# An adaptive-norm feed-forward kernel on eight cores: conditioning picked and applied by halves, bias picked on ScalarE, idle matmuls moved, first sum of squares moved ahead of quad 1

## The chip, the cores and the metric

The kernel runs on the eight NeuronCores of one Trainium2 chip. Cores 0 to 3 are one die, 4 to 7 the other. Each core has TensorE (PE: matmuls, with its weight loads, PEld, listed apart), VectorE (DVE), ScalarE (ACT), GpSimd (POOL) and SyncE (SP), which run their own instruction streams and meet at semaphores. The metric is device microseconds of the slowest core, the median of several runs.

## What is computed

Per core four of the 32 batch rows of x (64 x 512 each, so 256 rows of 512). The reference, cut down:

```python
w = weights[subjects]; b = bias[subjects]          # 8 subjects, 64x64 weights each
y = einsum('bct,bcd->bdt', x, w) + b[:, :, None]   # conditioning
def ternary(w):                                    # groups of 64 along a row, in bf16
    scale = clip(mean(abs(wg)), 1e-8, None)
    return clip(round(wg / scale), -1, 1) * scale
h = einsum('bsd,hd->bsh', y, ternary(W_fc))        # 512 -> 2048
h = square(relu(h))
hn = h * rsqrt(mean(square(h)) + eps)
out = x + einsum('bsh,dh->bsd', hn, ternary(W_proj))   # 2048 -> 512
```

## The kernel before

Every core handles its own 256 rows and all the weights. The order of every engine's work is written out by hand; semaphores carry the dependences. What comes in: `small_sb` (subject numbers, bias table, conditioning weights of all eight subjects) and `x_sb` by SP's queue, and the two weight matrices as ten chunks into `w_raw` by GpSimd's queue. Chunks 0, 1 and 2 are one, one and two quarters of quad 0 of W_fc (a quad is 512 hidden units); chunks 3 to 5 are its quads 1 to 3; chunks 6 to 9 are the quads of W_proj.

Conditioning comes first. VectorE makes one-hot rows of the subject numbers (`onehot8` L382, `onehot` L386), picks the bias by a multiplication (`bias_rhs`, L390), picks the 64x64 weights by two multiplications (`cond_mul`, L397, one for each half m of the 256 rows) and one reduction over both halves (`cond_sel`, L401). ScalarE copies that into the block-diagonal `cond_w` (L272, two copies of both halves). TensorE runs 12 matmuls on a zero tile whose results nobody reads (`idle`, L564), adds the bias to PSUM `y_ps` (L579), 5 more idle matmuls, then `y_product` (L570) for bank 0 (tiles 0 and 1, both halves) and bank 1.

Each chunk c of weights then goes the same way: `absolute(c)` on VectorE (L328), `means(c)` on TensorE (L511, group means by a block matrix), `half(c)` (L334), `mask(c)` (L342), `ternary(c)` (L349; it also needs `sign(c)` of ScalarE, L241) and `scale(c)` (L354) on VectorE, and `widen(c)` on ScalarE (L246, to 32 bits in `wt`). For W_fc `first_product(c)` follows on TensorE (L526); it needs `y_hi` (ScalarE L278) and `y_lo` (VectorE L406, `y_low`). When a quad q is complete, ScalarE makes `relu(q)` (L252), `square(q)` (L259, `h`) and `high(q)` (L262), VectorE `low(q)` (L359), and TensorE `squares(q)` (L537, the sum of squares as a product of `h` with itself). `projection(c)` (L549) is the second product. The end is: diagonal and row sum of `gram_ps` (L488, L491, L494), a power on GpSimd, and `x_sb` plus the scaled `acc_ps` (L500), stored in two halves (L216).

TensorE's order around quad 0 and 1 is: `means(2)`, `first_product(0)`, `first_product(1)`, `means(3)`, `first_product(2)`, 2 idle, `means(4)`, 6 idle, `means(5)`, `first_product(3)`, `means(6)`, `first_product(4)`, `squares(0)`, `means(7)`, `first_product(5)`, `squares(1)`, `means(8)`, `projection(6)` and so on.

Of the kernel before, what the change touches and what calls it, by code (L numbers as in the profile page):

```python
# [11 lines left out]
F32 = mybir.dt.float32  # L12
# [4 lines left out]
ALU = mybir.AluOpType  # L17
# [4 lines left out]
P = 128  # L22
GROUP = 64
TILES = 4
# [39 lines left out]
def build_adaln_ffn(nc, small, x, w_all, out):  # L64
# [10 lines left out]
    with ExitStack() as ctx:  # L75
# [6 lines left out]
        def sem(name):  # L82
            return ctx.enter_context(nc.semaphore(name))
# [58 lines left out]
        dve_consts = sem("dve_consts")  # L142
        act_ready = sem("act_ready")
        bias_step = sem("bias_step")
        cond_step = sem("cond_step")
        y_mm = sem("y_mm")
        y_hi_ready = sem("y_hi_ready")
# [87 lines left out]
        @block.scalar  # L235
        def _(act):
            def sign(c):
                act.wait_ge(w_in[c], 16)
                if c >= G_BUFS:
                    act.wait_ge(widened, c - G_BUFS + 1)  # L240
                nc.scalar.activation(part(w_tern, c), raw(c), ACT.Sign).then_inc(sign_ready, 1)  # L241

            def widen(c):
                act.wait_ge(scaled, c + 1)
                wait_wt_free(act, c)
                nc.scalar.copy(final_of(c), part(w_tern, c)).then_inc(widened, 1)  # L246

            def relu(q):
                act.wait_ge(z_mm, 4 * q + 4)
                if q > 0:  # L250
                    act.wait_ge(h_hi_ready, q)
                nc.scalar.activation(z_relu[:, :], z_ps[:, q % 2, :], ACT.Relu).then_inc(relu_done, 1)  # L252

            def relu_tiles():
                return z_relu[:, :].rearrange("p (j r) -> p j r", j=4)

            def square(q):
                act.wait_ge(relu_done, q + 1)
                nc.scalar.activation(h[:, q, :, :], relu_tiles(), ACT.Square).then_inc(h_ready, 1)  # L259

            def high(q):
                nc.scalar.activation(h_hi[:, q, :, :], relu_tiles(), ACT.Square).then_inc(h_hi_ready, 1)  # L262

            act.wait_ge(dve_consts, 2)
            nc.scalar.copy(act_first[:, :], ones8[:, 0:1]).then_inc(act_ready, 1)

            act.wait_ge(dve_consts, 3)
            act.wait_ge(cond_step, 6)
            for b in range(2):  # L270
                rows = slice(b * C, (b + 1) * C)
                nc.scalar.copy(cond_w[rows, :, b * C:(b + 1) * C], cond_sel[rows, :, :]).then_inc(cond_step, 1)  # L272
            sign(0)
            sign(1)
            for bank in range(2):
                act.wait_ge(y_mm, bank + 1)
                cols = slice(bank * 512, (bank + 1) * 512)
                nc.scalar.copy(y_hi[:, 2 * bank:2 * bank + 2, :].rearrange("p t r -> p (t r)"),  # L278
                               y_ps[:, cols]).then_inc(y_hi_ready, 1)
            widen(0)  # L280
            sign(2)
            widen(1)
            sign(3)
            widen(2)
            sign(4)
            relu(0)

            widen(3)
            sign(5)
            square(0)  # L290

            widen(4)
            sign(6)
            high(0)
            relu(1)

            widen(5)
            sign(7)
            square(1)
            high(1)  # L300

            widen(6)
            sign(8)
            relu(2)
            square(2)

            widen(7)
            sign(9)
            high(2)

            widen(8)
            relu(3)
            square(3)
            high(3)

            for j in (0, 2):
                act.wait_ge(scaled, LAST + 1 + j // 2)
                cols = slice(j * 512, (j + 1) * 512)
                nc.scalar.copy(final_of(LAST)[:, cols], part(w_tern, LAST)[:, cols]).then_inc(widened, 1)

        @block.vector
        def _(dve):
            def absolute(c):
                dve.wait_ge(w_in[c], 16)
                if c >= A_BUFS:
                    dve.wait_ge(mean_mm, c - A_BUFS + 1)
                    dve.wait_ge(mask_ready, c - A_BUFS + 1)
                nc.vector.tensor_scalar(part(w_abs, c).bitcast(I16), raw(c).bitcast(I16), 0x7FFF, None,  # L328
                                        ALU.bitwise_and).then_inc(abs_ready, 1)

            def half(c):
                dve.wait_ge(mean_mm, c + 1)
                n = width(c)
                nc.vector.tensor_scalar(w_half[:, c, 0:n], mean_ps[:, 0:n], HALF_FLOOR, None,  # L334
                                        ALU.max).then_inc(half_ready, 1)
# [15 lines left out]
            def scale(c):  # L351
                dve.wait_ge(tern_ready, c + 1)
                t = tiled(part(w_tern, c))
                nc.vector.tensor_tensor(t, t, half_of(c), ALU.mult).then_inc(scaled, 1)  # L354

            def low(q):
# [19 lines left out]
            nc.vector.tensor_scalar(diag[:, :], col_i[:, :], row_f[:, 0:1], None, ALU.is_equal  # L376
                                    ).then_inc(dve_consts, 1)

            dve.wait_ge(small_in, 16)  # L380
            nc.vector.tensor_copy(itok_f[:, :], small_sb[:, 0:MT]).then_inc(cond_step, 1)
            nc.vector.tensor_scalar(onehot8[:, :], small_sb[0:N_SUBJ, S_BATCH:S_SIDE], row_f[0:N_SUBJ, 0:1],  # L382
                                    None, ALU.is_equal).then_inc(bias_step, 1)
            dve.wait_ge(cond_step, 1)
            for m in range(MT):
                nc.vector.tensor_scalar(onehot[:, m, :], col_i[:, 0:N_SUBJ], itok_f[:, m:m + 1], None,  # L386
                                        ALU.is_equal).then_inc(cond_step, 1)
            dve.wait_ge(bias_step, 1)
            shape = [N_SUBJ, B, C]
            nc.vector.tensor_tensor(bias_rhs[:, :, :], onehot8[:, :].unsqueeze(2).to_broadcast(shape),  # L390
                                    small_sb[0:N_SUBJ, S_SIDE:S_COND].bitcast(F32).unsqueeze(1).to_broadcast(
                                        shape), ALU.mult).then_inc(bias_step, 1)
            dve.wait_ge(cond_step, 3)
            shape = [P, C, N_SUBJ]
            cond = small_sb[:, S_COND:].bitcast(F32).rearrange("p (d n) -> p d n", n=N_SUBJ)
            for m in range(MT):
                nc.vector.tensor_tensor(cond_mul[:, m, :, :], cond,  # L397
                                        onehot[:, m, :].unsqueeze(1).to_broadcast(shape),
                                        ALU.mult).then_inc(cond_step, 1)
            dve.wait_ge(cond_step, 5)  # L400
            nc.vector.tensor_reduce(cond_sel[:, :, :], cond_mul[:, :, :, :], AX.X, ALU.add).then_inc(cond_step, 1)  # L401
            def y_low(bank):
                dve.wait_ge(y_hi_ready, bank + 1)
                cols = slice(bank * 512, (bank + 1) * 512)
                tiles = slice(2 * bank, 2 * bank + 2)
                nc.vector.tensor_tensor(y_lo[:, tiles, :].rearrange("p t r -> p (t r)"), y_ps[:, cols],  # L406
                                        y_hi[:, tiles, :].rearrange("p t r -> p (t r)").bitcast(F32),
                                        ALU.subtract).then_inc(y_lo_ready, 1)

            absolute(0)  # L410
            absolute(1)
            half(0)
            mask(0)
            ternary(0)
            scale(0)
            y_low(0)
            half(1)
            y_low(1)
            mask(1)
            absolute(2)  # L420
# [83 lines left out]
        def _(pe):  # L504
# [57 lines left out]
            def idle(n):  # L562
                for _ in range(n):
                    nc.tensor.matmul(warm_ps, warm[:, 0:P], warm[:, :], start=True, stop=True)  # L564

            def y_product(bank):
                for t in (2 * bank, 2 * bank + 1):
                    for m in range(MT):
                        col = t * ROWS + m * P
                        mm = nc.tensor.matmul(y_ps[:, col:col + P], x_sb[:, m, t * P:(t + 1) * P],  # L570
                                              cond_w[:, m, :], start=False, stop=(t % 2 == 1 and m == MT - 1))
                mm.then_inc(y_mm, 1)

            pe.wait_ge(dve_consts, 1)
            idle(12)
            pe.wait_ge(bias_step, 2)
            pe.wait_ge(dve_consts, 2)
            for bank in range(2):
                nc.tensor.matmul(y_ps[:, bank * 512:(bank + 1) * 512], ones8[:, :],  # L579
                                 bias_rhs[:, :, :].rearrange("n b c -> n (b c)").unsqueeze(1).to_broadcast(  # L580
                                     [N_SUBJ, 2, ROWS]), start=True, stop=False)
            idle(5)
            pe.wait_ge(x_in, 16)
            pe.wait_ge(cond_step, 8)
            y_product(0)
            pe.wait_ge(dve_consts, 8)
            means(0)
            y_product(1)
            means(1)
            idle(3)  # L590
            means(2)
            first_product(0)
            first_product(1)
            means(3)
            first_product(2)
            idle(2)
            means(4)
            idle(6)

            means(5)  # L600
            first_product(3)
# [1 line left out]
            means(6)  # L603
            first_product(4)

            squares(0)
            means(7)
            first_product(5)

# [86 lines left out]
```

## Time and profile before

| what | value |
|---|---|
| time, median of 3 runs | 69.16 us (69.09 to 69.21) |
| the profiled execution's own time | 69.12 us |
| its span, slowest core (core 7) | 67.0 us (all cores 66.5 to 67.0) |
| TensorE busy with matmuls | 58.1 us (87%) |
| VectorE busy | 53.8 us (80%) |
| ScalarE busy | 44.2 us (66%) |
| GpSimd busy | 6.9 us (10%) |

The span is counted from a core's first instruction to its last. What is not in it, 2.12 us, lies around the program. Busy shares are averages over a start in which engines wait for each other, a middle, and an end in which TensorE alone works; the chain of waits and the timelines tell which of them sets the pace where.
### The profile page before, as it was taken

The numbers are of one execution on the slowest core, as the hardware profiler recorded it, in microseconds if no ns is written. First come the engines' busy times: TensorE is split into PE (matmuls) and PEld (weight loads), VectorE is DVE, ScalarE is ACT, GpSimd is POOL, SyncE is SP. The second block draws the span as 40 slices with busy tenths as digits, with TensorE's granted clock in tenths as the row PEclk, the third lists the DMA queues.
The fourth block names the chain that finished last, engine by engine and source line by source line (L and its number), as shares of the span: only waits on it lengthen the run. The fifth ranks groups of instructions, "written<-read, shape, count | busy, mean of one in ns | idle before, by whom it ended". The sixth has DMA issues, their size and how long they took to land.

```text
span 67.0 us, 924 instructions; the slowest of 8 cores (66.5 to 67.0 us)
## 1 busy us (share of the span) xinstructions
PE 58.1 (87%) x344; PEld 43.8 (65%) x344; DVE 53.8 (80%) x84; ACT 44.2 (66%) x39; POOL 6.9 (10%) x18
## 2 busy tenths in 40 slices
PE   2999999529669699999999999999999999999700
PEld 1333369229439136987999899878588988998400
DVE  4569604999969999999999999999999999642430
ACT  5300643847697679989999999999999996000000
POOL 3999300000000000000000000000000000004000
PEclk9999999999999999999999999999999999999999
DMA  0899999999999999995000000000000000000043
GB/s 0 204 226 186 171 153 139 154 174 157 149 142 191 169 181 164 183 186 83 0 0 0 10 0 0 0 0 0 0 0 0 0 0 0 0 10 0 0 182 131
DMA packets 2148, 5.60 MB, mean 84 GB/s; under 512 B 224, under 2 KB 480, under 8 KB 2144
## 3 DMA queue, kind: packets, MB, share of 16 engines
q0 software_dynamic: 1440, 4.19, 40.1%
q1 hardware_dynamic: 704, 1.35, 7.3%
q8 instruction: 3, 0.05, 0.3%
q14 instruction: 1, 0.01, 0.1%
HBM read 9.21 MB, written 0.52 MB: 145 GB/s over the span
## 4 chain that ended last, share of the span: by engine, by line
PE 72%; DVE 17%; issue 5%; DVEq 1%
PE acc_ps L549 21%; PE z_ps L526 17%; PE gram_ps L537 11%; PE acc_ps L564 10%; PE mean_ps L511 9%; DVE w_mask L342 4%; DVE w_abs L328 4%; PE z_ps L579 3%; DVE w_tern L354 3%; DVE w_half L334 2%; DVE w_tern L349 1%; PE z_ps L570 1%; DVE y_lo L406 1%; DVE x_sb L500 1%; DVEq L75 1%
## 5 line engine op out<-in xcount | busy, mean ns | idle before, releaser
L526 PE MATMUL z_ps<-y_hi,wt 128*128 128x256 f32 x64 | 16.4, 295 | 0.6 <-ACT wt L246 0.6
L246 ACT CAST wt<-w_tern 128x2048 fp32r<-128x2048 bf16 (+2 forms) x9 | 13.7, 1518 | 3.4 <-DVE w_tern L354 3.4
L241 ACT ACTIVATE w_tern<-w_raw 128x2048 bf16<-128x2048 bf16 (+2 forms) x10 | 15.5, 1564 | 0.0
L526 PE MATMUL z_ps<-y_lo,wt 128*128 128x256 f32 x64 | 15.5, 282 | 0.0
L526 PEld LDWEIGHTS z_ps<-y_hi,wt 128*128 128x128 f32 x64 | 12.2, 190 | 1.7 <-ACT wt L246 1.3
L549 PE MATMUL acc_ps<-wt,h_hi 128*128 128x512 f32 x32 | 13.1, 408 | 0.0
L549 PE MATMUL acc_ps<-wt,h_lo 128*128 128x512 f32 x32 | 12.5, 391 | 0.0
L526 PEld LDWEIGHTS z_ps<-y_lo,wt 128*128 128x128 f32 x64 | 12.2, 191 | 0.1
L511 PE MATMUL mean_ps<-w_abs,block_mean 128*128 128x512 bf16 (+2 forms) x40 | 8.6, 338 | 3.3 <-DVE w_abs L328 3.2
L564 PE MATMUL acc_ps<-warm 128*128 128x512 bf16 x28 | 9.4, 488 | 1.2 <-DVE warm L362 1.2
L342 DVE TENSOR_TENSOR w_mask<-w_abs,w_half 128x2048 bf16<-128x2048 bf16 (+2 forms) x10 | 10.1, 1006 | 0.1
L349 DVE TENSOR_TENSOR w_tern<-w_tern,w_mask 128x2048 bf16<-128x2048 bf16 (+2 forms) x9 | 8.9, 987 | 0.3
L354 DVE TENSOR_TENSOR w_tern<-w_tern,w_half 128x2048 bf16<-128x2048 bf16 (+2 forms) x9 | 8.9, 985 | 0.2
L334 DVE TENSOR_SCALAR w_half<-mean_ps 128x512 bf16<-128x512 f32 (+2 forms) x10 | 5.8, 579 | 3.1 <-PE mean_ps L511 3.1
L511 PEld LDWEIGHTS mean_ps<-w_abs,block_mean 128*128 128x128 bf16 x40 | 3.3, 98 | 7.1 <-DVE w_abs L328 5.1
L537 PE MATMUL gram_ps<-h 128*128 128x128 f32 x64 | 7.8, 275 | 0.0
L537 PEld LDWEIGHTS gram_ps<-h 128*128 128x128 f32 x64 | 7.6, 192 | 0.2
L549 PEld LDWEIGHTS acc_ps<-wt,h_hi 128*128 128x128 f32 x32 | 6.0, 188 | 1.4
L564 PEld LDWEIGHTS acc_ps<-warm 128*128 128x128 bf16 x28 | 3.0, 118 | 5.9 <-issue 3.5
L549 PEld LDWEIGHTS acc_ps<-wt,h_lo 128*128 128x128 f32 x32 | 6.0, 188 | 1.2
L328 DVE TENSOR_SCALAR w_abs<-w_raw 128x2048 int16<-128x2048 int16 (+2 forms) x10 | 5.8, 579 | 0.5 <-DMA w_raw<-w_all 0.5
L233 POOL TENSOR_TENSOR rinv<-ms_eps,minus_half 128x2 f32<-128x2 f32 x1 | 0.7, 717 | 53.5 <-DVE ms_eps L494 53.5
(44 smaller groups left out, 48.8 us busy)
## 6 DMA issues: line engine op xcount, KB each, us to landing
w_raw<-w_all POOLq DMA_DIRECT2D x7, 512.0 KB, 18.1
x_sb<-x SPq DMA_DIRECT2D x1, 512.0 KB, 5.3
out<-x_sb SPq DMA_DIRECT2D x2, 256.0 KB, 2.3
small_sb<-small SPq DMA_DIRECT2D x1, 291.0 KB, 3.1
w_raw<-w_all POOLq DMA_DIRECT2D x2, 128.0 KB, 5.9
w_raw<-w_all POOLq DMA_DIRECT2D x1, 256.0 KB, 6.8
```

The source lines that it names most:

```text
L241: nc.scalar.activation(part(w_tern, c), raw(c), ACT.Sign).then_inc(sign_ready, 1)
L246: nc.scalar.copy(final_of(c), part(w_tern, c)).then_inc(widened, 1)
L328: nc.vector.tensor_scalar(part(w_abs, c).bitcast(I16), raw(c).bitcast(I16), 0x7FFF, None, ALU.bitwise_and).then_inc(abs_ready, 1)
L334: nc.vector.tensor_scalar(w_half[:, c, 0:n], mean_ps[:, 0:n], HALF_FLOOR, None, ALU.max).then_inc(half_ready, 1)
L342: nc.vector.tensor_tensor(tiled(part(w_mask, c)), tiled(part(w_abs, c)), half_of(c), ALU.is_gt).then_inc(mask_ready, 1)
L349: nc.vector.tensor_tensor(t, t, part(w_mask, c), ALU.mult).then_inc(tern_ready, 1)
L354: nc.vector.tensor_tensor(t, t, half_of(c), ALU.mult).then_inc(scaled, 1)
L511: mm = nc.tensor.matmul(mean_ps[:, 0:n], block_mean[:, :], tiled(part(w_abs, c))[:, t, :], start=(t == 0), stop=(t == TILES - 1))
L526: mm = nc.tensor.matmul(z_ps[:, q % 2, j * ROWS:(j + 1) * ROWS], fc_stationary(q, j, t), y[:, t, :], start=(t == 0 and y is y_hi), stop=(t ...
L537: mm = nc.tensor.matmul(gram_ps[:, m, :], of_rows, of_rows, start=(q == 0 and j == 0 and m == 0), stop=(q == NQ - 1 and j == 3 and m == MT ...
L549: mm = nc.tensor.matmul(acc_ps[:, m, :], h_part[:, q, j, rows], tiled(final_of(c))[:, j, :], start=(q == 0 and j == 0 and h_part is h_hi), ...
L564: nc.tensor.matmul(warm_ps, warm[:, 0:P], warm[:, :], start=True, stop=True)
```

## The change

Four edits. The conditioning weights are multiplied and reduced half by half on VectorE, copied half by half on ScalarE, and `y_product` now takes a half m over all four tiles, so that both banks of `y_ps` are complete only in its second call. The bias is picked by four ScalarE activations (`Copy` with a scale per partition) instead of one VectorE multiplication. Of the idle matmuls 12 and 5 in front become 9 and none, 3 become 4, two are added ahead of `means(3)`, and 6 ahead of `means(5)` become 2. `square(0)` on ScalarE moves from behind `sign(5)` to right behind `relu(0)`, and `squares(0)` on TensorE from behind `first_product(4)` to right behind `means(4)`. On VectorE `half(0)` is put ahead of `absolute(1)`, and `half(1)` ahead of `y_low(0)`.

```diff
--- before.py
+++ after.py
@@ -142,6 +142,9 @@
         dve_consts = sem("dve_consts")
         act_ready = sem("act_ready")
         bias_step = sem("bias_step")
+        onehot8_ready = sem("onehot8_ready")
+        picked = sem("picked")
+        cond_ready = sem("cond_ready")
         cond_step = sem("cond_step")
         y_mm = sem("y_mm")
         y_hi_ready = sem("y_hi_ready")
@@ -265,11 +268,19 @@
             act.wait_ge(dve_consts, 2)
             nc.scalar.copy(act_first[:, :], ones8[:, 0:1]).then_inc(act_ready, 1)
 
+            act.wait_ge(small_in, 16)
+            act.wait_ge(onehot8_ready, 1)
+            for b in range(B):
+                nc.scalar.activation(bias_rhs[:, b, :], small_sb[0:N_SUBJ, S_SIDE:S_COND].bitcast(F32), ACT.Copy,
+                                     scale=onehot8[:, b:b + 1]).then_inc(bias_step, 1)
+
             act.wait_ge(dve_consts, 3)
-            act.wait_ge(cond_step, 6)
-            for b in range(2):
-                rows = slice(b * C, (b + 1) * C)
-                nc.scalar.copy(cond_w[rows, :, b * C:(b + 1) * C], cond_sel[rows, :, :]).then_inc(cond_step, 1)
+            for m in range(MT):
+                act.wait_ge(picked, m + 1)
+                for b in range(2):
+                    rows = slice(b * C, (b + 1) * C)
+                    nc.scalar.copy(cond_w[rows, m, b * C:(b + 1) * C],
+                                   cond_sel[rows, m, :]).then_inc(cond_ready, 1)
             sign(0)
             sign(1)
             for bank in range(2):
@@ -284,10 +295,10 @@
             widen(2)
             sign(4)
             relu(0)
+            square(0)
 
             widen(3)
             sign(5)
-            square(0)
 
             widen(4)
             sign(6)
@@ -376,29 +387,25 @@
             nc.vector.tensor_scalar(diag[:, :], col_i[:, :], row_f[:, 0:1], None, ALU.is_equal
                                     ).then_inc(dve_consts, 1)
 
-
             dve.wait_ge(small_in, 16)
             nc.vector.tensor_copy(itok_f[:, :], small_sb[:, 0:MT]).then_inc(cond_step, 1)
             nc.vector.tensor_scalar(onehot8[:, :], small_sb[0:N_SUBJ, S_BATCH:S_SIDE], row_f[0:N_SUBJ, 0:1],
-                                    None, ALU.is_equal).then_inc(bias_step, 1)
+                                    None, ALU.is_equal).then_inc(onehot8_ready, 1)
             dve.wait_ge(cond_step, 1)
             for m in range(MT):
                 nc.vector.tensor_scalar(onehot[:, m, :], col_i[:, 0:N_SUBJ], itok_f[:, m:m + 1], None,
                                         ALU.is_equal).then_inc(cond_step, 1)
-            dve.wait_ge(bias_step, 1)
-            shape = [N_SUBJ, B, C]
-            nc.vector.tensor_tensor(bias_rhs[:, :, :], onehot8[:, :].unsqueeze(2).to_broadcast(shape),
-                                    small_sb[0:N_SUBJ, S_SIDE:S_COND].bitcast(F32).unsqueeze(1).to_broadcast(
-                                        shape), ALU.mult).then_inc(bias_step, 1)
-            dve.wait_ge(cond_step, 3)
             shape = [P, C, N_SUBJ]
             cond = small_sb[:, S_COND:].bitcast(F32).rearrange("p (d n) -> p d n", n=N_SUBJ)
             for m in range(MT):
+                dve.wait_ge(cond_step, 3 + m)
                 nc.vector.tensor_tensor(cond_mul[:, m, :, :], cond,
                                         onehot[:, m, :].unsqueeze(1).to_broadcast(shape),
                                         ALU.mult).then_inc(cond_step, 1)
-            dve.wait_ge(cond_step, 5)
-            nc.vector.tensor_reduce(cond_sel[:, :, :], cond_mul[:, :, :, :], AX.X, ALU.add).then_inc(cond_step, 1)
+                dve.wait_ge(cond_step, 4 + m)
+                nc.vector.tensor_reduce(cond_sel[:, m, :], cond_mul[:, m, :, :], AX.X, ALU.add
+                                        ).then_inc(picked, 1)
+
             def y_low(bank):
                 dve.wait_ge(y_hi_ready, bank + 1)
                 cols = slice(bank * 512, (bank + 1) * 512)
@@ -408,13 +415,13 @@
                                         ALU.subtract).then_inc(y_lo_ready, 1)
 
             absolute(0)
+            half(0)
             absolute(1)
-            half(0)
             mask(0)
             ternary(0)
             scale(0)
+            half(1)
             y_low(0)
-            half(1)
             y_low(1)
             mask(1)
             absolute(2)
@@ -563,39 +570,40 @@
                 for _ in range(n):
                     nc.tensor.matmul(warm_ps, warm[:, 0:P], warm[:, :], start=True, stop=True)
 
-            def y_product(bank):
-                for t in (2 * bank, 2 * bank + 1):
-                    for m in range(MT):
-                        col = t * ROWS + m * P
-                        mm = nc.tensor.matmul(y_ps[:, col:col + P], x_sb[:, m, t * P:(t + 1) * P],
-                                              cond_w[:, m, :], start=False, stop=(t % 2 == 1 and m == MT - 1))
-                mm.then_inc(y_mm, 1)
+            def y_product(m):
+                pe.wait_ge(cond_ready, 2 * (m + 1))
+                for t in range(TILES):
+                    col = t * ROWS + m * P
+                    mm = nc.tensor.matmul(y_ps[:, col:col + P], x_sb[:, m, t * P:(t + 1) * P], cond_w[:, m, :],
+                                          start=False, stop=(t % 2 == 1 and m == MT - 1))
+                    if t % 2 == 1 and m == MT - 1:
+                        mm.then_inc(y_mm, 1)
 
             pe.wait_ge(dve_consts, 1)
-            idle(12)
-            pe.wait_ge(bias_step, 2)
+            idle(9)
+            pe.wait_ge(bias_step, B)
             pe.wait_ge(dve_consts, 2)
             for bank in range(2):
                 nc.tensor.matmul(y_ps[:, bank * 512:(bank + 1) * 512], ones8[:, :],
                                  bias_rhs[:, :, :].rearrange("n b c -> n (b c)").unsqueeze(1).to_broadcast(
                                      [N_SUBJ, 2, ROWS]), start=True, stop=False)
-            idle(5)
             pe.wait_ge(x_in, 16)
-            pe.wait_ge(cond_step, 8)
             y_product(0)
             pe.wait_ge(dve_consts, 8)
             means(0)
             y_product(1)
             means(1)
-            idle(3)
+            idle(4)
             means(2)
             first_product(0)
             first_product(1)
+            idle(2)
             means(3)
             first_product(2)
             idle(2)
             means(4)
-            idle(6)
+            squares(0)
+            idle(2)
 
             means(5)
             first_product(3)
@@ -603,7 +611,6 @@
             means(6)
             first_product(4)
 
-            squares(0)
             means(7)
             first_product(5)
```

TensorE's stream at the front (`warm` is the idle matmul, `z_ps<-bias_rhs` the bias, `z_ps<-cond_w,x_sb` the `y_product`, `mean_ps` the `means`). Before:

```order
L564 MATMUL acc_ps<-warm 128x512 [waits dve_consts]
L564 MATMUL acc_ps<-warm 128x512 x11
L579 MATMUL z_ps<-bias_rhs,ones 128x512 [waits dve_consts,bias_step]
L579 MATMUL z_ps<-bias_rhs,ones 128x512
L564 MATMUL acc_ps<-warm 128x512 x5
L570 MATMUL z_ps<-cond_w,x_sb 128x128 [waits cond_step,x_in]
L570 MATMUL z_ps<-cond_w,x_sb 128x128 x3
L511 MATMUL mean_ps<-w_abs,block_mean 128x128 [waits abs_ready,dve_consts]
```

The same place after the change:

```order
L571 MATMUL acc_ps<-warm 128x512 [waits dve_consts]
L571 MATMUL acc_ps<-warm 128x512 x8
L587 MATMUL z_ps<-bias_rhs,ones 128x512 [waits dve_consts,bias_step]
L587 MATMUL z_ps<-bias_rhs,ones 128x512
L577 MATMUL z_ps<-cond_w,x_sb 128x128 [waits cond_ready,x_in]
L577 MATMUL z_ps<-cond_w,x_sb 128x128 x3
L518 MATMUL mean_ps<-w_abs,block_mean 128x128 [waits abs_ready,dve_consts]
```

The five idle matmuls between the bias and the first `y_product` are gone, as are three in front of the bias.

ScalarE's stream from the end of quad 0 (`z_relu` is `relu`, `h` is `square`, `wt` is `widen`, `w_tern<-w_raw` is `sign`). Before:

```order
L252 ACTIVATE z_relu<-z_ps 128x1024 [waits z_mm]
L246 CAST wt<-w_tern 128x2048 [waits scaled]
L241 ACTIVATE w_tern<-w_raw 128x2048 [waits widened,w_in5]
L259 ACTIVATE h<-z_relu 128x1024 [waits relu_done]
L246 CAST wt<-w_tern 128x2048 [waits scaled]
```

The same place after the change:

```order
L255 ACTIVATE z_relu<-z_ps 128x1024 [waits z_mm]
L262 ACTIVATE h<-z_relu 128x1024 [waits relu_done]
L249 CAST wt<-w_tern 128x2048 [waits scaled]
L244 ACTIVATE w_tern<-w_raw 128x2048 [waits widened,w_in5]
L249 CAST wt<-w_tern 128x2048 [waits scaled]
```

The square of quad 0 has moved up past one `widen` and one `sign`.

TensorE's stream from `means(4)` after the change (`gram_ps` is `squares`):

```order
L518 MATMUL mean_ps<-w_abs,block_mean 128x512 x3
L544 MATMUL gram_ps<-h 128x128 [waits h_ready]
L544 MATMUL gram_ps<-h 128x128 x7
L571 MATMUL acc_ps<-warm 128x512 x2
L518 MATMUL mean_ps<-w_abs,block_mean 128x512 [waits half_ready,abs_ready]
```

Before, six idle matmuls stood in the place of the eight of `squares(0)` and two idle ones.

## Rows read from the trace of the kernel before

**Rows 1.** Spans and granted clock of all cores

```profile
core 0: 66.8 us, clock 0.964
...
core 7: 67.0 us, clock 1.000
```

**Rows 2.** Chain that ended last, core 7: start, length (us), what

```profile
6.50 2.08 PE z_ps L579 x4
...
26.29 3.82 PE z_ps L526 x32
...
34.98 1.79 PE gram_ps L537 x16
36.76 0.86 PE mean_ps L511 x4
```

**Rows 3.** Timeline, core 0, TensorE: start, length (us), instruction

```profile
1.20 4.13 PE L564 MATMUL acc_ps<-warm 128*128 128x512 bf16 x12 [1.20 <-DVE warm L362]
5.39 1.98 PE L579 MATMUL z_ps<-bias_rhs,ones 8*128 8x512 f32 x4
7.30 1.25 PE L564 MATMUL acc_ps<-warm 128*128 128x512 bf16 x5
8.65 1.13 PE L570 MATMUL z_ps<-cond_w,x_sb 128*128 128x128 f32 x8
9.62 0.39 PE L511 MATMUL mean_ps<-w_abs,block_mean 128*128 128x128 bf16 x4
...
13.83 0.68 PE L511 MATMUL mean_ps<-w_abs,block_mean 128*128 128x256 bf16 x4 [2.01 <-DVE w_abs L328]
...
17.70 1.04 PE L511 MATMUL mean_ps<-w_abs,block_mean 128*128 128x512 bf16 x4
```

**Rows 4.** Timeline, core 0, VectorE and ScalarE

```profile
2.03 0.19 ACT L266 COPY act_first<-ones 8x1 f32<-8x1 f32 x1
...
4.53 0.21 DVE L382 TENSOR_SCALAR onehot<-small_sb,row_f 8x4 f32<-8x4 int32 x1
...
5.27 1.27 DVE L397 TENSOR_TENSOR cond_mul<-small_sb,onehot 128x512 f32<-128x512 f32 x2
...
7.71 0.50 DVE L328 TENSOR_SCALAR w_abs<-w_raw 128x512 int16<-128x512 int16 x2
7.89 0.62 ACT L272 COPY cond_w<-cond_sel 64x128 f32<-64x128 f32 x2 [5.67 <-DVE cond_sel L401]
...
10.04 0.29 DVE L334 TENSOR_SCALAR w_half<-mean_ps 128x128 bf16<-128x128 f32 x1 [1.83 <-PE mean_ps L511]
...
18.78 0.69 DVE L334 TENSOR_SCALAR w_half<-mean_ps 128x512 bf16<-128x512 f32 x1 [1.16 <-PE mean_ps L511]
```

**Rows 5.** One stretch of core 7: PE, PEld, DVE, ACT, POOL busy, clock, DMA

```profile
25.00:58.00 33.00, 32.91 (x217) 28.41 (x217) 32.56 (x38) 30.88 (x24) 0.00 (x0) 1.00 0.19 33
```

**Rows 6.** The same view, one stretch of core 0

```profile
14.00:18.00 4.00, 4.00 (x22) 3.79 (x21) 3.52 (x7) 2.77 (x3) 0.00 (x0) 0.57 1.08 170
```

**Rows 7.** Timeline, core 7, all engines

```profile
10.91 0.29 DVE L334 TENSOR_SCALAR w_half<-mean_ps 128x128 bf16<-128x128 f32 x1 [2.58 <-PE mean_ps L511]
...
18.96 0.69 DVE L334 TENSOR_SCALAR w_half<-mean_ps 128x512 bf16<-128x512 f32 x1 [0.53 <-PE mean_ps L511]
...
21.78 1.02 ACT L252 ACTIVATE z_relu<-z_ps 128x1024 f32<-128x1024 f32 x1 [0.46 <-PE z_ps L526]
...
23.70 1.46 PE L564 MATMUL acc_ps<-warm 128*128 128x512 bf16 x6
...
23.94 1.90 ACT L246 CAST wt<-w_tern 128x2048 fp32r<-128x2048 bf16 x1 [1.14 <-DVE w_tern L354]
...
27.56 1.04 ACT L259 ACTIVATE h<-z_relu 128x1024 f32<-128x1024 f32 x1
...
34.56 1.89 ACT L246 CAST wt<-w_tern 128x2048 fp32r<-128x2048 bf16 x1
```

**Rows 8.** Timeline, core 4, ScalarE: `sign(3)`

```profile
15.55 1.91 ACT L241 ACTIVATE w_tern<-w_raw 128x2048 bf16<-128x2048 bf16 x1 [0.43 <-DMA w_raw<-w_all]
```

## The prediction, made before the changed kernel had run

> **What bounds the kernel now.** I read the list of cores first, then the chain of waits, then the timelines of two cores side by side. The cores end within half a microsecond of each other, core 0 at 66.8 us and core 7 at 67.0 [rows 1], so a change helps only as far as it helps all of them. In the chain of core 7 (what released what, backwards from the end) the reader is to see three stretches: TensorE with idle matmuls, bias and conditioning at the front; VectorE from the first `half` on; TensorE again from `first_product(3)` at 26.29 to the end [rows 2].
>
> The front: on core 0 TensorE ran 12 idle matmuls, the bias at 5.39, 5 idle ones at 7.30, `y_product` at 8.65, `means(0)` at 9.62 [rows 3], and only then could VectorE do `half(0)`, at 10.04, for which it had stood idle 1.83 us [rows 4]. On core 7 it was later, bias 6.50 and `half(0)` at 10.91 [rows 2, 7].
>
> But core 0 did not end 0.9 us earlier. TensorE had nothing to do for 2.01 us before `means(2)` at 13.83 [rows 3], and in the stretch from 14 to 18 its granted clock was 0.57, mostly the 1.2 GHz level [rows 6], where core 7 shows 1.000 over its whole span [rows 1]. So `means(3)` ended late and VectorE waited 1.16 us for it before `half(3)` at 18.78; on core 7 that was 18.96 [rows 4, 7]. From `half(3)` to the end both cores need the same: 66.8 - 18.78 = 48.02 and 67.0 - 18.96 = 48.04. **Two questions decide the time:** when `half(3)` starts on the worst core, and what the 48.0 becomes.
>
> In the 33 us from 25 to 58 on core 7 TensorE is busy 32.91 and VectorE 32.56 [rows 5]. Both are full. TensorE can be relieved only by as much as VectorE and ScalarE run ahead of it.
>
> **The front, step by step, on core 0.** `onehot8` is there at 4.53 + 0.21 = 4.74 [rows 4]. Then four activations of 8x64 on ScalarE. No such row exists. The nearest below is the copy of 8x1, 0.19 us; above, the copy of 64x128, two in 0.62, 0.31 each [rows 4]. Four cost 0.76 to 1.24; the shape lies between, nearer the longer row once a scale per partition is read, and I take 1.05. The bias is ready at 5.8 and TensorE starts it at 5.85, 0.46 later than before; the nine idle matmuls are done before. (The Trainium skill, ScalarE: Activation LUTs, What ACT_TABLE_LOAD costs, gives 186 ns plus 0.833 ns per element, 93 ns more for a per-partition operand, and 93 ns of overlap between neighbours; an estimate from that page is 1.05 us for the four, so the sum would be the same by it.)
>
> The bias passes take 7.30 - 5.39 = 1.91 [rows 3] and end at 7.76. The five idle matmuls are gone, and the first half of `cond_w` is not late: before, both halves took VectorE from 5.27 to 7.89, when ScalarE could copy [rows 4], so one half is there at 5.27 + 1.31 = 6.6 and copied by 7.2; the second by 8.51 as before at the latest, and wanted at 9.0. `y_product(0)` starts at 7.8 instead of 8.65, **0.85 earlier**, `means(0)` at 8.77, `half(0)` at 9.19. Now `absolute(1)` stands between `half(0)` and `mask(0)`; it used to lie in VectorE's wait. Two of them take 0.50 and one about 0.29, so it adds 0.21 [rows 4]. `mask(0)` is 0.64 earlier. Both `y_hi` copies now follow the second `y_product`, near 9.96; VectorE has `mask(0)` to `half(1)` to do until about 11.0, which hides the first. If it did not, `y_low(0)` and all behind it on VectorE would be late by some 0.1. `half(1)` against `y_low(0)` is only an exchange.
>
> So `means(2)` comes at 13.2. Behind `first_product(1)` there are now two idle matmuls ahead of `means(3)`. Five took 1.25 at the high level [rows 3], so two are about 0.44 there and twice that, 0.87, at 1.2 GHz. On core 7 they vanish in the wait for `absolute(3)` (VectorE's own wait there was 0.53 [rows 7]). On core 0 TensorE was the late one, and they lie on the path. `means(3)` is then between 0.64 - 0.44 = 0.20 earlier and 0.87 - 0.64 = 0.23 later if the clock's fall moves along with the work; if it stays where it was in time, more of `first_product(0)` runs at 2.4 GHz and up to 0.64 is kept. I take **0.3 earlier** for `half(3)`, from -0.23 to +0.64. On core 7, with the bias starting at 5.3 but partly at 1.2 GHz (`half(0)` at about 9.3, 1.6 earlier, less 0.21), it is 1.4 earlier. The weights must be there: the latest `sign(3)`, on core 4, waited for its transfer until 15.55 [rows 8], and neither `widen(2)` nor `absolute(3)` is pulled ahead of that by more than ScalarE's own slack.
>
> **The middle.** On core 7 `relu(0)` ends at 22.80 and ScalarE then idles 1.14 before `widen(3)` at 23.94; `square(0)` takes 1.04 [rows 7] and fits in that hole: 22.84 to 23.88. It costs nothing; on a core whose hole is gone it would delay `widen(3)` by up to 1.04. `squares(0)` starts at 23.92, where six idle matmuls stood from 23.70 [rows 7], lasts 1.79 [rows 2] to 25.71, two idle ones end at 26.14, `means(5)` adds 0.86 [rows 2]: `first_product(3)` starts at 27.0 instead of 26.29, 0.72 later. Against that, 1.79 is gone behind `first_product(4)`: **1.07 net**. What is late next? `first_product(5)` would start at 37.62 - 1.07 = 36.55 (36.76 + 0.86 = 37.62 before [rows 2]), and `widen(5)` ends at 34.56 + 1.89 = 36.45 [rows 7]: a margin of 0.1. So the 1.07 is kept whole, and a hair more would not have been.
>
> **The sum.** Core 0: half(3) at 18.48, plus 48.02 - 1.07, is 65.43. Core 7: 67.0 - 1.4 - 1.07 = 64.5. The slowest core is one of those whose clock falls, 65.4, and with the 2.12 us around the span 67.5 us. The profiled 69.12 is 0.04 below the median of 69.16, which I neglect.
>
> **Rivals.** (A) The forecast, 67.2 to 67.9. (B) The front comes through whole: the clock does not fall before `means(3)`, or falls early enough. For it: core 7 shows that it can stay at 1.000. Against: the pause before `means(2)` stays about 2 us. Then `half(3)` is 0.64 to 1.4 earlier: 69.16 - 1.07 - 0.64 = 67.4 down to 66.7; where it is told from A, 66.6 to 67.2. (C) The front gives nothing on the worst core, because the two idle matmuls run at 1.2 GHz ahead of `means(3)`: 69.16 - 1.07 = 68.1, up to 68.3. (D) The middle gives nothing, because the margin of 0.1 is used up by a VectorE or ScalarE that did not come ahead: 69.16 - 0.3 = 68.8. Against it: these engines' work itself is unchanged and full. (E) The edits do nothing together: front as in C and middle as in D, 69.1 to 69.3. (F) Slower, by one mechanism: TensorE now stands still on core 0 from the ninth idle matmul at about 4.7 to 5.85, and the clock is low in the conditioning. At 1.2 GHz the bias takes 1.91 more, both `y_product`s and the means between up to 1.2 more; `half(0)` would be 3.1 - 0.85 = 2.3 later and the time 69.16 + 2.3 + 0.2 - 1.07 = 70.6. It decides once `half(3)` is over 1.07 later than now. Against it: nine matmuls in a row before it, and core 7 had its clock up after 5.3 us of them. The Trainium skill (TensorE: Matmul & The Clock Gate, HAM oscillation — how this bites in real kernels) says that long idle gaps of TensorE drop its clock and that the work behind them then starts cold; rows 6 show that for the pause of 2.01 us, and no row shows it for one of 1.2.
>
> **How the numbers follow.** A 0.47, B 0.18, C 0.16, D 0.08, E 0.05, F 0.06. The prediction is A's, 67.5 us. To leave out no more than 2 in 10 the range takes in B and C and the near side of D: 66.7 to 68.5. A measurement here tells about 0.2%, 0.14 us, from no change: faster takes A to D, 0.89, the same most of E, 0.04, slower F and a part of E, 0.07.
>
> **What would show it.** First `half` about 0.85 us earlier on the cores that rose early and 1.6 on the late ones; ScalarE's four picks in 1.05 us; `half(3)` near 18.4 at worst; `square(0)` between `relu(0)` and `widen(3)` with no wait left; `half(3)` to end 46.95 instead of 48.0; no new wait of TensorE ahead of `first_product(5)`. The prediction is wrong if the bias passes run at 1.2 GHz on every core, or if TensorE waits for `widen` from 36 us on.

## The result: slower, because the front ran at 1.2 GHz

| | before | after |
|---|---|---|
| median of 20 runs each | 69.09 us | 69.41 us |
| lowest | 68.92 us | 69.06 us |
| profiled execution: its time, its span | 69.12, 67.0 us | 69.45, 67.7 us |

The ratio is 1.005 with a 95% interval of 1.0032 to 1.0068: the change makes the kernel half a percent slower, where 2.4% faster was forecast. Here and below ratios and intervals leave out the executions in the slower state (one die at a lowered clock, or over 1.5% above the fastest of their kernel), while medians are over all runs. The cores of the kernel after, to be compared with [rows 1]:

```profile
core 3: 65.1 us, clock 0.974
core 4: 67.7 us, clock 1.000
...
core 6: 66.3 us, clock 0.942
```

Six cores lie between 67.3 and 67.7 us and show a granted clock of 1.000; the two with lower mean clocks end earliest. The timeline of TensorE on core 4, the slowest, tells why that column misleads here (start, length in us, instruction; x8 are eight passes):

```profile
1.20 4.02 PE L571 MATMUL acc_ps<-warm 128*128 128x512 bf16 x9 [1.20 <-DVE warm L373]
5.78 3.78 PE L587 MATMUL z_ps<-bias_rhs,ones 8*128 8x512 f32 x4 [0.56 <-ACT bias_rhs L274]
9.48 2.08 PE L577 MATMUL z_ps<-cond_w,x_sb 128*128 128x128 f32 x8
11.35 0.63 PE L518 MATMUL mean_ps<-w_abs,block_mean 128*128 128x128 bf16 x4
11.78 1.97 PE L577 MATMUL z_ps<-cond_w,x_sb 128*128 128x128 f32 x8
13.59 0.39 PE L518 MATMUL mean_ps<-w_abs,block_mean 128*128 128x128 bf16 x4
13.81 1.03 PE L571 MATMUL acc_ps<-warm 128*128 128x512 bf16 x4
```

The four bias passes need 3.78 us; before they needed 1.98 [rows 3]. Eight passes of `y_product` need 2.08 instead of 1.13. The first four passes of `means` take 0.63, the second four 0.39 as before. So everything up to about 13.5 us goes at half rate, and the column of the granted clock says 1.00 all the same (the third column from the end, behind the five busy times; each row is a stretch of 4 us):

```profile
6.00:10.00 4.00, 4.00 (x6) 1.45 (x7) 1.94 (x4) 2.12 (x6) 1.27 (x4) 1.00 1.14 163
10.00:14.00 4.00, 4.00 (x25) 3.79 (x24) 1.67 (x5) 0.80 (x2) 0.00 (x0) 1.00 1.04 161
```

The level has to be read from the durations: in these traces the column shows 1.00 at 1.2 GHz until the clock has first risen. Core 7 of before, which rose last of its eight, shows 1.000 as well; I had taken that for the best case. VectorE and ScalarE on core 4 of after:

```profile
4.35 0.21 DVE L392 TENSOR_SCALAR onehot<-small_sb,row_f 8x4 f32<-8x4 int32 x1
...
4.66 1.06 ACT L274 ACTIVATE bias_rhs<-small_sb,onehot 8x64 f32<-8x64 f32 x4 [2.43 <-DVE onehot L392]
...
7.71 0.51 ACT L282 COPY cond_w<-cond_sel 64x64 f32<-64x64 f32 x2 [0.76 <-DVE cond_sel L406]
...
12.02 0.29 DVE L345 TENSOR_SCALAR w_half<-mean_ps 128x128 bf16<-128x128 f32 x1 [3.88 <-PE mean_ps L518]
12.23 0.28 DVE L339 TENSOR_SCALAR w_abs<-w_raw 128x512 int16<-128x512 int16 x1
...
20.48 0.69 DVE L345 TENSOR_SCALAR w_half<-mean_ps 128x512 bf16<-128x512 f32 x1 [0.53 <-PE mean_ps L518]
```

The four picks take 1.06 us and the second half of `cond_w` is there at 8.22, long before it is wanted: nothing there is late. VectorE waits 3.88 us for the first group means. `half(0)` comes at 12.02 where core 0 had 10.04 [rows 4], `half(3)` at 20.48 instead of 18.78. Core 3, with the clock up for the bias but not for `y_product`:

```profile
1.20 3.46 PE L571 MATMUL acc_ps<-warm 128*128 128x512 bf16 x9 [1.20 <-DVE warm L373]
5.50 1.98 PE L587 MATMUL z_ps<-bias_rhs,ones 8*128 8x512 f32 x4 [0.84 <-ACT bias_rhs L274]
7.41 2.07 PE L577 MATMUL z_ps<-cond_w,x_sb 128*128 128x128 f32 x8
```

The middle did nearly what it should. In the chain of waits of core 4 (start, length, what) `squares(0)` follows right behind `relu(0)` and `square(0)`, and from there to its last product TensorE waits for nobody:

```profile
23.29 1.03 ACT z_relu L255
...
24.35 1.06 ACT h L262
...
25.46 2.05 PE gram_ps L544 x16
27.51 0.43 PE acc_ps L571 x2
27.94 0.86 PE mean_ps L518 x4
28.80 3.83 PE z_ps L533 x32
...
38.22 3.91 PE z_ps L533 x32
```

From `half(3)` to the end it is 67.7 - 20.48 = 47.2 us, 0.8 less than the 48.0 of before. So the front cost core 4 1.8 us against its own trace of before (`half(3)` at 18.68 there), and the middle gave 0.8 back; against the slowest core of before, which started late as well (`half(3)` at 18.96 [rows 7]), it is 1.5 lost, 0.8 won, and the span went from 67.0 to 67.7. The time rose by less than the span, 0.33 us: what lies around the span was 69.12 - 67.0 = 2.12 us before and is 69.45 - 67.7 = 1.75 now. Why is not shown.

### The profile page after: what moved, and what is told of

Its sections match the earlier page's. It is cut to its first block, busy times and chain, and to the rows that moved or that the text cites. A ratio compares the mean times of both kernels' runs of the same rounds, so it can differ in the third digit from the quotient of the medians.

```text
span 67.7 us, 913 instructions; the slowest of 8 cores (65.1 to 67.7 us)
## 1 busy us (share of the span) xinstructions
PE 59.4 (88%) x335; PEld 44.8 (66%) x335; DVE 53.7 (79%) x84; ACT 45.7 (67%) x45; POOL 6.8 (10%) x18
## 4 chain that ended last, share of the span: by engine, by line
PE 72%; DVE 9%; ACT 6%; DMA 5%; issue 2%; DVEq 1%; ACTq 0%
PE acc_ps L556 21%; PE z_ps L533 20%; PE gram_ps L544 11%; PE mean_ps L518 7%; PE z_ps L587 6%; PE z_ps L577 6%; DMA small_sb<-small 5%; ACT bias_rhs L274 2%; ACT h L262 2%; ACT wt L249 2%; DVE w_mask L353 2%; DVE w_tern L365 2%; ACT z_relu L255 2%; DVE w_abs L339 2%; DVE y_lo L413 1%
## 5 line engine op out<-in xcount | busy, mean ns | idle before, releaser
L571 PE MATMUL acc_ps<-warm 128*128 128x512 bf16 x19 | 6.9, 500 | 1.2 <-DVE warm L373 1.2
L225 POOL DMA_DIRECT2D w_raw<-w_all x10 | 5.6, 562 | 0.8 <-POOLq L680 0.8
```

## The experiments

Each was timed in rounds with the kernel before on the same chip; ratios are to that, with 95% intervals. Theory 1: too few idle matmuls leave TensorE at 1.2 GHz through bias and conditioning. Theory 2: ScalarE delivers the bias late, and the pause this makes keeps the clock down. Later theory 1 is split: in 1a only the idle matmuls ahead of the bias count, in 1b those behind it are needed too.

**e4: the kernel before with three idle matmuls fewer ahead of the bias.**

```diff
-            idle(12)
+            idle(9)
```

> The kernel before with 9 instead of 12 idle matmuls ahead of the bias, nothing else. The bias is then picked by VectorE at 4.8 to 5.4 us and TensorE pauses at most 0.4 us. Theory 1: the clock is still at 1.2 GHz for bias and y_product on most cores, half(0) near 12, time 70 or more. Theory 2 (pause by ScalarE's late bias): no loss, 69.0 to 69.2.

Measured: 71.40 us, ratio 1.035 (1.0326 to 1.0375). One number in the source costs 2.4 us. TensorE of its core 0:

```profile
1.20 4.02 PE L564 MATMUL acc_ps<-warm 128*128 128x512 bf16 x9 [1.20 <-DVE warm L362]
5.15 3.78 PE L579 MATMUL z_ps<-bias_rhs,ones 8*128 8x512 f32 x4
8.86 2.31 PE L564 MATMUL acc_ps<-warm 128*128 128x512 bf16 x5
10.96 1.92 PE L570 MATMUL z_ps<-cond_w,x_sb 128*128 128x128 f32 x8
```

VectorE has picked the bias at 4.92, before the idle matmuls end, and it starts at 5.15 without a pause; still it is slow. Here the five idle matmuls behind it run slowly too. Four of the eight cores look like this (spans 69.2 to 69.4), the other four had their bias passes in 1.98 to 2.14 us (65.6 to 66.6). Theory 2 falls as the cause of the slow bias.

**e6: the changed kernel with the bias picked by VectorE.**

```diff
-            for b in range(B):
-                nc.scalar.activation(bias_rhs[:, b, :], ..., ACT.Copy, scale=onehot8[:, b:b + 1])
+            nc.vector.tensor_tensor(bias_rhs[:, :, :], onehot8 ..., ALU.mult).then_inc(bias_step, 1)
```

> The changed kernel with the bias picked by VectorE again in one multiplication, all else as changed (9 idle matmuls, none behind). The bias would start at 5.1 to 5.4 us instead of 5.4 to 5.9. Theory 1: still at 1.2 GHz on most cores, time 69.2 to 69.5, at most the 0.5 us earlier start is won. Theory 2 (ScalarE's late bias makes the pause that keeps the clock down): bias 1.98 us, time 67.5.

Measured: 69.09 us, ratio 1.0006 (0.9984 to 1.0029). Core 7 of its profiled execution, and then core 3:

```profile
5.15 3.78 PE L586 MATMUL z_ps<-bias_rhs,ones 8*128 8x512 f32 x4
8.86 2.08 PE L576 MATMUL z_ps<-cond_w,x_sb 128*128 128x128 f32 x8
```

```profile
5.15 2.36 PE L586 MATMUL z_ps<-bias_rhs,ones 8*128 8x512 f32 x4
7.44 1.16 PE L576 MATMUL z_ps<-cond_w,x_sb 128*128 128x128 f32 x8
```

As theory 1 says, six cores are still slow, with the pause gone. On the other two the clock rose during the bias and stayed up. The spans show what hangs on it: the six end at 67.0 to 67.3, cores 3 and 5 at 64.0 and 64.2. ScalarE's pick itself costs 0.4% (1.005 against 1.0006), some 0.3 us, since TensorE waits for it: 5.78 against 5.15.

**e2: the middle alone.** The kernel before with `square(0)` and `squares(0)` moved.

```diff
             relu(0)
+            square(0)
...
-            square(0)
...
             means(4)
-            idle(6)
+            squares(0)
+            idle(2)
...
-            squares(0)
```

> The kernel before with only square(0), squares(0) and the six idle matmuls of the middle changed as in the change. If the middle is worth what the prediction says, 69.1 - 1.07 = 68.0. The changed kernel's slow cores need 47.2 us from half(3) to the end instead of 48.0, so 0.85 would give 68.25. If the pace of VectorE and ScalarE takes it all, 69.1.

Measured: 68.52 us, ratio 0.9933 (0.9901 to 0.9965), single runs from 67.92 to 69.01. ScalarE of its core 0:

```profile
21.48 1.02 ACT L252 ACTIVATE z_relu<-z_ps 128x1024 f32<-128x1024 f32 x1 [0.44 <-PE z_ps L526]
22.54 1.06 ACT L259 ACTIVATE h<-z_relu 128x1024 f32<-128x1024 f32 x1
23.66 1.90 ACT L246 CAST wt<-w_tern 128x2048 fp32r<-128x2048 bf16 x1
```

The square fits in the hole ahead of `widen(3)`, as worked out. The profiled execution was the fastest (67.92), and there `half(3)` at 18.68 on core 0 to its end at 65.7 is 47.0: 1.0 won. The median won only 0.5. No profile of a slower execution of it exists, so where the other half goes is open.

**e8: the front alone.** The changed kernel with `square(0)` and `squares(0)` back in their old places.

```diff
             relu(0)
-            square(0)
...
+            square(0)
...
             means(4)
-            squares(0)
-            idle(2)
+            idle(6)
...
+            squares(0)
```

> All of the change at the front (halves, bias on ScalarE, idle matmuls 9, 0, 4, 2), square(0) and squares(0) where they were. If the middle is worth 0.6 to 0.9 us: 69.4 + 0.6 to 0.9 = 70.0 to 70.3 us. If the middle is worth nothing where the front is late: 69.4.

Measured: 70.68 us, ratio 1.0219 (1.0162 to 1.0277). The front of the change by itself costs 2.2%, and the middle gives back about 1.2 us of it (1.0219 against 1.005, both to the kernel before; the medians differ by 1.3), more than the 0.6 to 0.9 expected. Core 4 of its profiled execution, the slowest (span 68.7), had the bias in 3.77 us.

**e1: idle matmuls of the front as before, 12 and 5.**

```diff
-            idle(9)
+            idle(12)
...
+            idle(5)
             pe.wait_ge(x_in, 16)
```

> The changed kernel with the idle matmuls at the front as before: 12 ahead of the bias, 5 behind it. Theory 1 (too few idle matmuls leave TensorE at 1.2 GHz through bias and conditioning): the bias takes 1.98 us again, y_product of a half 1.1 us, first half at about 10.2 us, time 68.1 to 68.4, about 1.2% faster than before. Theory 2 (the bias comes late from ScalarE and the pause before it drops the clock): bias 3.8 us and half at 12 us as in the changed kernel, time 69.4.

Measured: 68.39 us, ratio 0.9896 (0.9862 to 0.9929). The bias is back at 1.98 us on seven cores and 2.10 on the eighth; core 6:

```profile
1.20 4.55 PE L571 MATMUL acc_ps<-warm 128*128 128x512 bf16 x12 [1.20 <-DVE warm L373]
5.67 1.98 PE L587 MATMUL z_ps<-bias_rhs,ones 8*128 8x512 f32 x4
```

So eight idle matmuls which compute nothing are worth 1.5% of this kernel. But it is not clearly better than e2 (0.9933, the intervals overlap), which lacks everything the change did to the conditioning: the halves show no gain where the five idle matmuls still stand in front of `y_product`.

**e3: 12 ahead, none behind.**

```diff
-            idle(9)
+            idle(12)
```

> The changed kernel with 12 idle matmuls instead of 9 ahead of the bias and still none behind it. Theory 1a (the count ahead of the bias decides): the clock is up for the bias and stays up, half(0) at 9.2 to 9.5, time 67.4 to 67.7. Theory 1b (the five behind the bias are needed as well, bias and y_product do not hold the clock): y_product of a half takes 2 us on some cores, half(0) at 10 to 11 there, time 68 to 69.

Measured: 68.68 us over all six runs, from 67.56 to 73.66; the ratio of 0.9876 (0.9816 to 0.9937) rests on only three of them. In the profiled execution (68.80) the bias passes take 1.98 to 2.26 us on all cores, and then the cores part. Cores 3 and 5 have their first `half` at 9.19 and 8.59, as early as forecast; cores 1, 2 and 6 at 10.4 to 10.6, for different reasons. On core 2 the clock is low again behind the bias (eight passes of `y_product` in 2.08), and on core 6 too (1.67 and 2.02), where TensorE had stood 0.48 us for x. On core 1, the slowest, `y_product` goes at the high level, and it is the first chunk of weights that is late. TensorE, and then VectorE's `absolute(0)`:

```profile
7.92 1.16 PE L577 MATMUL z_ps<-cond_w,x_sb 128*128 128x128 f32 x8
10.15 0.38 PE L518 MATMUL mean_ps<-w_abs,block_mean 128*128 128x128 bf16 x4 [1.08 <-DVE w_abs L339]
```

```profile
9.71 0.29 DVE L339 TENSOR_SCALAR w_abs<-w_raw 128x512 int16<-128x512 int16 x1 [2.25 <-DMA w_raw<-w_all]
```

So twelve ahead bring the bias to the high level, but do not keep the clock up behind it on every core, as theory 1b has it; that is seen on two of the eight.

**e5: 9 ahead, 5 behind.**

```diff
+            idle(5)
             pe.wait_ge(x_in, 16)
```

> The changed kernel with only the five idle matmuls behind the bias restored (9 ahead, 5 behind). Theory 1a (the count ahead of the bias decides): the bias stays at 3.8 us on most cores, the five add 1.2 to 2.3 us, time 70.5 to 71. Theory 1b (what is missing is work behind the bias): y_product at the high level, time 68.5 to 69.

Measured: 71.24 us, ratio 1.0294 (1.0235 to 1.0353). The five help nothing if the nine did not suffice: on cores 1, 2 and 4 the bias takes 3.78 us and the five idle ones 2.31. That is 1a; the five are work to be waited for. Nor do they hold the clock up: on cores 3, 6 and 7 it was up for the bias (1.98) and low again for `y_product` (1.91 to 1.92).

**e7: the pause behind `means(1)` filled.** e1 with nine idle matmuls there.

```diff
             means(1)
-            idle(4)
+            idle(9)
```

> The changed kernel with 12 and 5 idle matmuls at the front again, and 9 instead of 4 behind means(1), so that the pause before means(2) is about 0.3 us instead of 1.4. If the spread between cores and runs comes from the clock falling in that pause: half(3) on no core later than half(0) + 8.2 us, time 67.9 to 68.2, against 68.4. If it comes from when the clock first rises: no change against 68.4.

Measured: 68.36 us, ratio 0.9861 (0.9821 to 0.9902): the same as e1, with runs from 67.77 to 69.01. In its profiled execution every core has `half(3)` 8.1 us behind `half(0)`, so the filled pause took away the late fall of the clock that e1 shows on its core 3. These are `half(2)` and `half(3)` of that core of e1, where VectorE waited for `means(3)`:

```profile
15.58 0.42 DVE L345 TENSOR_SCALAR w_half<-mean_ps 128x256 bf16<-128x256 f32 x1
...
20.44 0.69 DVE L345 TENSOR_SCALAR w_half<-mean_ps 128x512 bf16<-128x512 f32 x1 [1.78 <-PE mean_ps L518]
```

Between them lie 4.86 us, on e1's other cores 3.60 to 3.61. What sets the time in e7's profiled execution (69.01, its longest) is the first half: from 9.95 on core 2 to 11.97 on core 0. On core 0 the clock had risen early (the twelve idle matmuls in 4.38 us) and was low again behind the bias, with the five idle ones in place:

```profile
6.02 1.98 PE L587 MATMUL z_ps<-bias_rhs,ones 8*128 8x512 f32 x4 [0.45 <-ACT bias_rhs L274]
7.93 2.31 PE L571 MATMUL acc_ps<-warm 128*128 128x512 bf16 x5
```

Both of the alternatives expected hold in part, and the median did not move.

**e9: bias on VectorE, 14 idle matmuls ahead, none behind.** Besides e6's edit:

```diff
-            idle(9)
+            idle(14)
```

> The changed kernel with the bias on VectorE, 14 idle matmuls ahead of it and none behind. At 0.43 us each the idle ones end at 7.2 us at the latest, the bias at 9.1. If longer work ahead of the bias is what lets the clock be up and stay up: half(0) at 9.3 to 10.5 on every core, time 67.6 to 68.1. If the clock falls again behind the bias, whatever stood ahead: y_product of a half 2 us on some cores, time 68.5 and a spread of over 1 us.

Measured: 69.42 us over all six runs, from 67.64 to 71.28; too wide for a verdict. The bias takes 1.98 us on all cores of the profiled execution. On core 6, the slowest, TensorE then stood 0.86 us for x, and `y_product` ran at the low level (2.07); on cores 2, 4 and 6 `absolute(0)` had to wait for its weights until 9.4 to 10.2.

**e10: bias on VectorE, 12 and 5.** Against e1 only the engine of the bias differs. Besides e6's edit:

```diff
-            idle(9)
+            idle(12)
...
+            idle(5)
             pe.wait_ge(x_in, 16)
```

> The changed kernel with the bias on VectorE and 12 and 5 idle matmuls as before. Against e1 (bias on ScalarE, 68.39): where 12 idle matmuls end at 5.2 us or later they hide either pick, so 68.2 to 68.4; if ScalarE's pick costs here too, 68.0.

Measured: 68.40 us, ratio 0.9886 (0.985 to 0.9922), e1's within the intervals. Twelve idle matmuls hide ScalarE's pick.

**e11: 16 ahead, none behind, bias on ScalarE.**

```diff
-            idle(9)
+            idle(16)
```

> The changed kernel with 16 idle matmuls instead of 9 ahead of the bias, none behind, bias on ScalarE. They end at 6.2 to 8.0 us. If the clock then stays up: half(0) at 9.6 to 11.3, time 68.0 to 68.5 with little spread, and the halves win nothing, as TensorE is the late one. If it falls all the same: 69 or more.

Measured: 68.21 us, ratio 0.9874 (0.9835 to 0.9912); five of six runs within 68.04 to 68.45, the sixth at 70.57. Core 1:

```profile
1.20 5.10 PE L571 MATMUL acc_ps<-warm 128*128 128x512 bf16 x16 [1.20 <-DVE warm L373]
6.23 1.98 PE L587 MATMUL z_ps<-bias_rhs,ones 8*128 8x512 f32 x4
8.13 1.16 PE L577 MATMUL z_ps<-cond_w,x_sb 128*128 128x128 f32 x8
...
9.35 1.11 PE L577 MATMUL z_ps<-cond_w,x_sb 128*128 128x128 f32 x8
```

This core ends at 64.7 us, the slowest at 66.3. With e1, e7 and e10 it beats both kernels by 1% or more, by the ratios; which of the four is best these intervals don't tell.

## Why the prediction was wrong

The step that failed is the one that took "the bias passes take 7.30 - 5.39 = 1.91" over to a kernel with fewer matmuls ahead of them, and with it the 0.85 us for `y_product` and `half(0)`. The nine idle matmuls were looked at only for whether they end in time; that they are what brings the clock up, and that the bias would meet the low level on six of eight cores, was not in the sum. What showed it stood in the trace of before. Core 7:

```profile
1.20 5.30 PE L564 MATMUL acc_ps<-warm 128*128 128x512 bf16 x12 [1.20 <-DVE warm L362]
6.43 2.15 PE L579 MATMUL z_ps<-bias_rhs,ones 8*128 8x512 f32 x4
```

The same twelve took 4.13 us on core 0 [rows 3]. On core 7 the clock rose only at the end of the twelfth or in the bias behind it.

- **Picks on ScalarE:** 1.05 forecast, 1.06 measured. The estimate from the Trainium skill (ScalarE: Activation LUTs, What ACT_TABLE_LOAD costs) was 1.05 as well; the trace agrees. Called a delay of 0.46, it costs about 0.3 (e6).
- **Bias and `y_product`:** 1.91 and 0.97 forecast from start to start, 3.70 and 1.87 measured on core 4 (5.78, 9.48, 11.35). `half(0)` forecast 9.19, measured 12.02. This is rival F, which had been given 0.06. Its sum, `half(0)` 2.3 later, is near the 2.08 by which core 4 came later than in its own trace of before (9.94). Its total, 70.6, was too high: on core 4 `half(3)` follows `half(0)` by 8.5 us instead of the 8.7 of core 0 before, the slowest core of before was a late starter already and the 2.3 was added to it as if it were not, and what lies around the span was 1.75 instead of 2.12.
- **Its mechanism was half right.** F blamed the standstill between idle matmuls and bias. e6 and e4 have no such standstill to speak of and are slow all the same; what counts for the bias is how many idle matmuls stand ahead. The 0.06 rested on "core 7 had its clock up after 5.3 us of them", which spoke against the change rather than for it: nine last 4.0 us. The 5.30 us of core 7 beside the 4.13 of core 0 meant that the first rise may come as late as the twelfth.
- **`absolute(1)` behind `half(0)`:** forecast 0.21 more on the path, measured 12.43 - 12.02 = 0.41 from `half(0)` to `mask(0)`, against 0.33 before on core 0 (10.04 to 10.37): 0.08. Harmless.
- **The two idle matmuls ahead of `means(3)`:** forecast to cost 0.44 to 0.87 on cores whose clock falls. On core 4 they ended before `absolute(3)` was done (VectorE's wait is 0.53, as on core 7 before [rows 7]) and cost nothing. Where the clock did fall behind the pause before `means(2)` the waits fit the term: on core 3 of e1, cores 1 and 5 of e3, core 2 of e10 and core 0 of e11 VectorE waited 1.74 to 1.81 us ahead of `half(3)`, against 1.16 to 1.36 on the six such cores of before. In each of these four executions the slowest core is one of them. No run takes the two alone out of the changed kernel, so that they are the reason is argued, not shown.
- **The middle:** 1.07 forecast, 0.8 in the changed kernel's trace, 1.0 in e2's. `squares(0)` took 2.05 instead of 1.79 on core 4 (from a standstill; in e2 too), and the later `first_product(5)` 3.91 instead of 3.82. In the times it was 0.5 (e2) to 1.2 us (e8 against after). It was mis-sized a little; the mechanism held.
- **The halves:** that `y_product` need no longer wait was right and brought nothing by itself: e1 and e2 do not differ clearly. Where `half(0)` did come at 8.6 to 9.2 (e3, cores 3 and 5) another core of the same execution came at 10.6, and the time is the slowest core's.
- **The first chunk of weights:** the forecast looked only at `sign(3)` for late weights. With an earlier `y_product` the next thing to be late on some cores is chunk 0: `absolute(0)` started at 9.71 on core 1 of e3, at 9.99 on core 5 of e11 and at 10.61 on core 1 of e1, each time behind its transfer, and no `half(0)` can come before it. On core 4 of the changed kernel it started at 7.85 and held up nothing.
- **Around the span:** 2.12 us taken over, 1.75 measured. That alone puts the time 0.37 us below the sum, the other way from the miss.

## What to carry to other kernels

Idle matmuls that compute nothing can be the most valuable ones: before taking some away, find from the durations when each core's clock first rises, in the worst core and not the best, and price the work behind them at the low level. Three of them, out of twelve, were worth 2.4 us here (e4). Do not read the level from the granted-clock column alone; cores that had not risen yet showed 1.00. On eight cores with rises at different times, a gain at the front counts only if every core gets it.

## What the runs showed that I had not expected

- The granted clock of 1.00 for stretches in which bias passes took 0.93 us each instead of 0.48, up to about 13.5 us into the program.
- After a rise the clock was low again behind the bias on core 3 of the changed kernel (bias 1.98, the next eight passes 2.07), with TensorE standing 0.84 us ahead of the bias and busy since. The same shows on cores of e3, e4, e5, e7, e8 and e9, with five idle matmuls behind the bias (e4, e5, e7) or fourteen ahead of it (e9), and on no core of the profiled executions of e1, e2, e10 and e11. On most of these cores TensorE had stood 0.3 us or more ahead of the bias or of `y_product`, on core 2 of e4 it had not, and cores 2 and 5 of e8 stood 0.24 and 0.50 us and stayed up. In e6, which has no pause there, both cores that rose stayed up, while in the changed kernel both fell again. So a pause may well play a part in this second fall, though not in the slow bias. No run separates it from the bias passes themselves, which look busy and do not keep the clock up.
- Twelve runs of e6 lie within 0.4 us, six of e9 spread over 3.6. In every execution of e6 the slowest core ends at 67.2 to 67.6 us, and several end near it. In five of six of e9 one core ends at 67.0 to 69.2 and the other seven at 64.4 to 66.4. A steady time can be that of cores which are all late.
